# One packed input transfer, a LayerNorm in three batches, 18 products on zeros, and a new order for every engine

## The chip, the cores and the metric

The kernel runs on all 8 cores of one Trainium2 chip, as one program with different data on each core. The cores sit on two dies, 0 to 3 and 4 to 7. The metric is the device time of the slowest core in microseconds (us). The cores exchange nothing: each one computes its own 128 of the 1024 tokens and redoes what the tokens share (LayerNorm, keys and values of all tokens).

## The reference

One block over 1024 tokens of width 256, batch 1. In short:

```python
xn = layernorm(x)                                 # 1024 x 256, eps 1e-5
q, k, v = xn @ Wq, xn @ Wk, xn @ Wv               # 8 heads, each with two halves of 16 for q and k, 32 for v
o1 = softmax(causal(q1 @ k1.T / 4)) @ v           # differential attention
o2 = softmax(causal(q2 @ k2.T / 4)) @ v
o = o1 - lam * o2                                 # lam from four vectors of 16, plus lambda_init
s = (rms_norm(o) * g * (1 - lambda_init)) @ Wo
# mixture of experts: 16 experts of width 176 in 4 groups, best 2 groups, best 4 experts of them; 2 shared experts
cw = routing weights from sigmoid(xn @ gate.T) and a bias
y = sum_e cw[:, e] * ((silu(xn @ w1[e]) * (xn @ w3[e])) @ w2[e])  +  the same for the shared experts without weight
out = x + s * silu(y)
```

## The kernel before, in words

Every core holds every eighth token as its "own" 128 tokens (`xo`) and all 1024 tokens as 8 tiles of 128 (`xn`). Five engines run lists of named parts. `ORDER` holds one list each for TensorE (`pe`), ScalarE (`act`), VectorE (`dve`) and GpSimd (`pool`); a part is a function of the same name in the block of each engine that takes part in it. Semaphores join them, so an order decides what stands behind what on an engine, and nothing else. Products that must be exact are made as three products of a high and a low half (`three`, lines 252 to 254).

The front: SyncE issues all input transfers in one fixed sequence: two pairs of token tiles, the constants `c_early`, the own tokens, Wk, the other two pairs, Wq, the router's `gw`, the small vectors `vec`, and then the expert weights with Wv among them. TensorE starts with `WARM` = 34 products on a tile of zeros (line 369), whose output nobody reads. VectorE takes the LayerNorm moments of tiles 0 to 3 (line 616) and of the own tokens (line 621), adds up the variances (lines 625, 627), GpSimd takes the power -0.5 (line 813, five columns at once), and VectorE refines it with four small steps (lines 631, 632, 639, 640). `ORDER["dve"]` puts `wk_parts` (line 650, the low half of Wk, which waits for Wk and ScalarE's high half, line 510) before these steps. VectorE normalises tiles 0 and 2 (line 644) and the own tokens (line 646), ScalarE tiles 1 and 3 (line 506). TensorE transposes tiles 0 to 3 (line 333), then the own tokens (line 375), ScalarE copies the latter out (line 518), and TensorE makes the queries (line 384) and the keys of the first 512 tokens (lines 348 to 356). Tiles 4 to 7 form the second LayerNorm batch.

The middle: 7 attention steps (`scores`, `maxima`, `exponentials`, `combine`, `transpose`) are interleaved with 9 expert units (`split_up`, `up`, `tanh`, `hidden`, `hidden_t`, `down`). Scores of step s wait for the exponentials of step s - 1, `transpose` for `combine` (line 764 on VectorE), `up` of unit u for `hidden` of unit u - 1 and for the low half of its weights, which GpSimd makes (line 835, 16 times). The routing weights (`route_scores` to `route_weights`, lines 721 to 744) are ten small VectorE operations that `hidden` of unit 1 waits for; `set_apart` (line 829) spreads the queries over block rows on GpSimd.

The tail: `weighted_sum`, the head variance, `spread`, the last `down`, `output`, and three VectorE operations before the store.

## Time and profile before

| | value |
|---|---|
| median of 3 runs | 90.3 us (89.87 to 90.36) |
| the profiled execution | 90.17 us, of which the slowest core's span is 88.4 us |
| spans of the 8 cores | 87.5 to 88.4 us |
| granted TensorE clock | 1.000 on seven cores, 0.997 on one |
| TensorE busy | 81.4 us, 92% of the span, 643 products |
| VectorE busy | 61.7 us, 70% |
| ScalarE busy | 49.1 us, 56% |
| GpSimd busy | 44.4 us, 50% |
| transfers | 12.40 MB, mean 140 GB/s |
| the chain that ended last | 80% TensorE, 9% VectorE, 4% issue, 3% ScalarE |

The spans are counted from the first to the last instruction of a core; 1.8 us of the execution lie around the slowest one. Of the 81.4 us that TensorE is busy, 10.4 us are the 34 products on zeros. "PEld" is TensorE's weight load, which overlaps its products.

### The profile page before, as it was taken

To read this page: it belongs to the slowest core of one execution; us is meant where nothing else is said; L and a number is where in the kernel's file an instruction comes from. 1 tells how busy PE (TensorE), PEld (TensorE's weight loads), DVE (VectorE), ACT (ScalarE), POOL (GpSimd) and SP (SyncE) were. 2 spreads that over 40 slices of the span, in tenths; PEclk is the share of its full clock that TensorE was granted. 3 is DMA by queue.
4 is the path that set the end of the run, shared out by engine and by line. 5 is a ranking of instruction groups with operands and counts; after the bars stand their busy time and mean duration, and the time that the engine had idled before them with its cause. 6 is when DMAs were issued, how large, how long until landed. Compare 5 with 4: busy or idle time off the path is not lost.

```text
span 88.4 us, 1776 instructions; the slowest of 8 cores (87.5 to 88.4 us)
## 1 busy us (share of the span) xinstructions
PE 81.4 (92%) x643; PEld 65.7 (74%) x643; DVE 61.7 (70%) x154; ACT 49.1 (56%) x113; POOL 44.4 (50%) x37
## 2 busy tenths in 40 slices
PE   4999989999999999999999998699999979999950
PEld 1334457887897899899889976689899957998630
DVE  0263599899989998899598659857756395564450
ACT  5000267798442569954998897348845962331210
POOL 3025004009999991998608968008867087007000
PEclk9999999999999999999999999999999999999999
DMA  0948999999999600000393900873000000000001
GB/s 4 323 91 273 293 285 363 301 320 328 290 297 351 282 38 0 0 7 0 103 396 94 389 31 4 319 227 124 0 0 0 7 0 0 7 0 0 0 0 59
DMA packets 4727, 12.40 MB, mean 140 GB/s; under 512 B 912, under 2 KB 1392, under 8 KB 4720
## 3 DMA queue, kind: packets, MB, share of 16 engines
q1 hardware_dynamic: 4720, 12.30, 42.7%
q8 instruction: 5, 0.08, 0.4%
q14 instruction: 2, 0.02, 0.1%
HBM read 12.16 MB, written 0.13 MB: 139 GB/s over the span
## 4 chain that ended last, share of the span: by engine, by line
PE 80%; DVE 9%; issue 4%; ACT 3%; POOL 1%; ACTq 0%; DVEq 0%; POOLq 0%
PE ps L252 12%; PE ps L369 12%; PE ps L253 11%; PE ps L254 11%; PE ps L452 9%; PE ps L434 4%; DVE probs L764 3%; PE ps L310 3%; PE ps L443 2%; PE ps L348 2%; PE ps L333 2%; PE ps L352 2%; PE ps L356 2%; PE ps L466 2%; ACT probs L558 2%
## 5 line engine op out<-in xcount | busy, mean ns | idle before, releaser
L835 POOL TENSOR_TENSOR up_lo<-up_w,up_hi 128x704 fp32r<-128x704 f32 x16 | 29.2, 1833 | 15.2 <-ACT up_hi L591 15.2
L709 DVE TENSOR_REDUCE negmax<-ps 128x1 f32<-128x1024 f32 (+7 forms) x16 | 11.8, 753 | 3.1 <-PE ps L406 3.1
L558 ACT ACTIVATE probs<-ps,negmax 128x1024 f32<-128x1024 f32 (+7 forms) x16 | 11.8, 745 | 3.5 <-DVE negmax L709 3.5
L591 ACT ACTIVATE up_hi<-up_w 128x704 fp32r<-128x704 f32 x16 | 12.8, 797 | 1.6 <-PE ps L254 1.6
L452 PE MATMUL ps<-down_w,hid_t 128*128 128x256 f32 (+1 forms) x50 | 12.6, 385 | 0.0
L252 PE MATMUL ps<-up_hi,xo_hi 128*128 128x352 f32 x32 | 11.8, 369 | 0.1
L369 PE MATMUL ps<-zeros 128*128 128x512 bf16 x34 | 10.4, 482 | 1.3 <-POOL zeros L815 1.3
L764 DVE SCALAR_TENSOR_TENSOR probs<-probs,coef 128x1024 f32<-128x1024 f32 (+7 forms) x8 | 10.5, 1322 | 0.2
L673 DVE SCALAR_TENSOR_TENSOR th<-th,ps 128x176 f32<-128x176 f32 x18 | 6.0, 332 | 6.4 <-ACT th L538 6.3
L253 PE MATMUL ps<-up_lo,xo_hi 128*128 128x352 f32 x32 | 10.3, 323 | 0.0
L254 PE MATMUL ps<-up_hi,xo_lo 128*128 128x352 f32 x32 | 10.3, 322 | 0.0
L452 PEld LDWEIGHTS ps<-down_w,hid_t 128*128 128x128 f32 (+1 forms) x50 | 8.9, 190 | 1.1 <-ACT hid_t L583 0.2
L369 PEld LDWEIGHTS ps<-zeros 128*128 128x128 bf16 x34 | 4.0, 119 | 7.3 <-issue 3.8
L538 ACT ACTIVATE th<-ps 128x176 f32<-128x176 f32 x18 | 5.6, 320 | 6.1 <-PE ps L254 6.1
L252 PE MATMUL ps<-k_hi,qb_hi 128*128 128x512 f32 (+3 forms) x24 | 8.9, 372 | 0.0
L253 PE MATMUL ps<-k_lo,qb_hi 128*128 128x512 f32 (+3 forms) x24 | 8.3, 346 | 0.0
L254 PE MATMUL ps<-k_hi,qb_lo 128*128 128x512 f32 (+3 forms) x24 | 8.3, 344 | 0.0
L434 PE MATMUL ps<-c_early,probs 128*128 128x128 f32 x36 | 5.9, 276 | 1.8 <-DVE probs L764 1.8
L675 DVE SCALAR_TENSOR_TENSOR hid<-th,route,ps 128x176 f32<-128x176 f32 x16 | 6.4, 398 | 0.6
L252 PEld LDWEIGHTS ps<-up_hi,xo_hi 128*128 128x128 f32 x32 | 6.1, 190 | 0.5 <-DVE hid L675 0.4
L581 ACT ACTIVATE hid_t<-ps 128x384 f32<-128x384 f32 (+1 forms) x9 | 4.1, 456 | 3.7 <-PE ps L443 3.6
L253 PEld LDWEIGHTS ps<-up_lo,xo_hi 128*128 128x128 f32 x32 | 6.1, 190 | 0.1
(124 smaller groups left out, 161.8 us busy)
## 6 DMA issues: line engine op xcount, KB each, us to landing
up_w<-w SPq DMA_DIRECT2D x9, 704.0 KB, 10.5
down_w<-w SPq DMA_DIRECT2D x6, 384.0 KB, 7.7
probs<-xk SPq DMA_DIRECT2D x4, 256.0 KB, 4.9
down_w<-w SPq DMA_DIRECT2D x3, 256.0 KB, 9.4
wraw<-wk SPq DMA_DIRECT2D x1, 256.0 KB, 6.5
wraw<-wq SPq DMA_DIRECT2D x1, 256.0 KB, 7.3
wraw<-wv SPq DMA_DIRECT2D x1, 256.0 KB, 9.1
wraw<-wo SPq DMA_DIRECT2D x1, 256.0 KB, 13.1
```

The lines of the kernel that those rows point to most:

```text
L252: nc.tensor.matmul(out_ps, a_hi, b_hi, start=first, stop=False)
L253: nc.tensor.matmul(out_ps, a_hi, b_lo, start=False, stop=False)
L254: return nc.tensor.matmul(out_ps, a_lo, b_hi, start=False, stop=last)
L369: nc.tensor.matmul(bank(3), zeros[:, 0:P], zeros[:, :], start=True, stop=True)
L434: last = nc.tensor.transpose(bank(B_T, P, j % 4 * P), probs[:, s % 2, 0, j * P:(j + 1) * P], ident)
L452: last = nc.tensor.matmul(bank(B_ACC, E), hid_t[0:m, u % 2, n], down_w[0:m, u % SLOTS, n], start=u == 0 and n == 0, stop=m == LAST)
L558: last = nc.scalar.activation(probs[:, s % 2, c, first * P:first * P + w], ps[:, base:base + w], ACT.Exp, bias=negmax[:, a, c:c + 1], accu ...
L591: nc.scalar.activation(up_hi[:, u % 2, kh], up_w[:, u % SLOTS, kh], ACT.Copy).then_inc(s_uphi, 1)
L675: nc.vector.scalar_tensor_tensor(hid[:, (u % RING * 2 + e) * INTER:(u % RING * 2 + e + 1) * INTER], th[:, e], weight, bank(B_UP + e, INTER ...
L709: last = nc.vector.tensor_reduce(negmax[:, a, c:c + 1], ps[:, base:base + (a + 1) * P], axis=X, op=ALU.max, negate=True)
L764: last = nc.vector.scalar_tensor_tensor(p1, p2, coef[:, a, 1:2], p1, ALU.mult, ALU.add)
L835: pool.tensor_tensor(out=up_lo[:, u % 2, kh], in0=up_w[:, u % SLOTS, kh], in1=up_hi[:, u % 2, kh].bitcast(F32), op=ALU.subtract).then_inc( ...
```

## The change

Six inputs (own tokens, `c_early`, `c_late`, `gate_t`, `vecs` and what they held) are laid side by side on the host into one array of 653 floats per partition, `packed`, and fetched by one transfer instead of five. SyncE gets an order list like the other engines: packed comes third, Wv and Wk follow, the third pair of tokens, Wq, the fourth pair. The 34 products on zeros become 18. The LayerNorm has three batches instead of two: tiles 0 to 3, the own tokens by themselves, tiles 4 to 7. Tile 3 is normalised by VectorE instead of ScalarE (`BY_ACT`). `wk_parts` stands behind both normalisations on VectorE; the moments of tiles 4 to 7 are parts of their own. `keys` makes the products with the high half of x for both halves of the heads first, and those with its low half last. The queues of TensorE, ScalarE, VectorE and GpSimd are laid anew from end to end. The number of real products, activations and vector operations stays the same but for one more set of the four small refining steps, one more bn/variance step and one more power. The diff, cut (what is left out is renaming, and lists that go on in the same way):

```diff
-WARM = 34
+WARM = 18
+BATCHES = ((0, 4), (4, 1), (5, 4))
+BY_ACT = (1, 5, 7)
...
+    "sp": listed("""
+        x 0, x 1, packed, weight 2, weight 1, x 2, weight 0, x 3, up 0, up 1, down 0, up 2, down 1, up 3, up 4, down 2, up 5, down 3, down 4,
+        weight 3, down 5, up 6, up 7, down 6, down 7, up 8, down 8
+    """),
     "pe": listed("""
-        x_transposed 0, own, queries, keys 0, x_transposed 1, up 0 0, logits, up 0 1, keys 1, values_in 0, values_in 1, scores 0 0, scores 0 1,
...
+        own, x_transposed 0, queries, keys 0, logits, up 0 0, values_in 0, x_transposed 1, up 0 1, values_in 1, keys 1, values_in 2, scores 0 0,
+        hidden_t 0, up 1 0, scores 0 1, up 1 1, scores 1 0, values_in 3, scores 1 1, scores 2 0, transpose 0 0, down 0, transpose 0 1, up 2 0,
+        hidden_t 1, up 2 1, scores 2 1, scores 3 0, transpose 1 0, down 1, transpose 1 1, up 3 0, hidden_t 2, scores 3 1, transpose 2 0, up 3 1,
+        transpose 2 1, scores 4 0, up 4 0, down 2, hidden_t 3, scores 4 1, up 4 1, transpose 3 0, down 3, up 5 0, transpose 3 1, scores 5 0, up 5 1,
+        scores 5 1, hidden_t 4, weighted_sum 0 0, down 4, scores 6 0, transpose 4 0, up 6 0, up 6 1, hidden_t 5, scores 6 1, down 5, up 7 0,
+        transpose 5 0, weighted_sum 0 1, transpose 6 0, up 7 1, weighted_sum 1 0, weighted_sum 1 1, hidden_t 6, up 8 0, variance, up 8 1,
+        hidden_t 7, down 6, hidden_t 8, down 7, spread, down 8, output 0, output 1
     """),
     "act": listed("""
-        wk_parts, normalise 0, own, x_transposed 0, queries, normalise 1, keys 0, x_transposed 1, wv_parts, tanh 0 0, split_up 1 0, logits, lambda,
...
+        wv_parts, wk_parts, normalise 0, own, x_transposed 0, queries, logits, normalise 1, split_up 1 0, x_transposed 1, tanh 0 0, values_in 0,
+        tanh 0 1, keys 0, lambda, values_in 1, split_up 1 1, split_up 2 0, keys 1, exponentials 0 0, values_in 2, split_up 2 1, hidden_t 0,
+        exponentials 0 1, tanh 1 0, exponentials 1 0, values_in 3, split_up 3 0, tanh 1 1, transpose 0 0, split_up 3 1, transpose 0 1,
+        exponentials 1 1, hidden_t 1, exponentials 2 0, tanh 2 0, tanh 2 1, split_up 4 0, transpose 1 0, exponentials 2 1, transpose 1 1,
...
     "dve": listed("""
-        wk_parts, normalise 0, moments 1, x_transposed 0, normalise 1, lambda_dots, queries, keys 0, x_transposed 1, hidden 0 0, lambda,
...
+        moments 0, moments 1, variances 0, moments_own, variances 1, normalise_own, normalise 0, wk_parts, moments 2, x_transposed 0, queries,
+        moments 3, variances 2, normalise 1, lambda_dots, route_scores, x_transposed 1, hidden 0 0, lambda, keys 0, hidden 0 1, keys 1, maxima 0 0,
+        route_groups, route_experts, route_weights, maxima 0 1, maxima 1 0, combine 0, hidden 1 0, hidden 1 1, maxima 1 1, maxima 2 0, combine 1,
+        maxima 2 1, maxima 3 0, hidden 2 0, hidden 2 1, combine 2, hidden 3 0, maxima 3 1, hidden 3 1, maxima 4 0, combine 3, maxima 4 1,
+        hidden 4 0, hidden 4 1, maxima 5 0, combine 4, maxima 5 1, hidden 5 0, hidden 5 1, maxima 6 0, hidden 6 0, combine 5, maxima 6 1,
+        hidden 6 1, combine 6, l_eps, hidden 7 0, heads_out 0, heads_out 1, squares, hidden 7 1, variance, hidden 8 0, hidden 8 1, factors, spread
     "pool": listed("""
-        split_up 1 0, split_up 1 1, set_apart 0 0, split_up 2 0, split_up 2 1, set_apart 0 1, split_up 3 0, split_up 3 1, split_up 4 0,
-        split_up 4 1, split_up 5 0, split_up 5 1, split_up 6 0, split_up 6 1, split_up 7 0, split_up 7 1, split_up 8 0, split_up 8 1
+        roots 0, roots 1, own, wv_parts, constants, roots 2, split_up 1 0, set_apart 4 0, set_apart 4 1, split_up 1 1, split_up 2 0, split_up 2 1,
+        set_apart 0 0, split_up 3 0, split_up 3 1, split_up 4 0, split_up 4 1, set_apart 0 1, split_up 5 0, split_up 5 1, split_up 6 0,
+        split_up 6 1, split_up 7 0, split_up 7 1, split_up 8 0, split_up 8 1
     """),
...
-        c_early = sb("c_early", [P, C_EARLY])
-        c_late = sb("c_late", [P, C_LATE])
-        vec = sb("vec", [P, V_ALL])
-        gw = sb("gw", [P, KH, EXPERTS])
...
-            tokens(0)
-            tokens(1)
-            sp.dma_start(c_early[:, :], early).then_inc(d_early, 16)
-            sp.dma_start(xo_raw[:, :], xo).then_inc(d_xo, 16)
-            sp.dma_start(wraw[:, 1], wk).then_inc(d_wk, 16)
-            tokens(2)
-            tokens(3)
-            sp.dma_start(wraw[:, 0], wq).then_inc(d_wq, 16)
-            sp.dma_start(gw[:, :, :], gate_t).then_inc(d_gate, 16)
-            sp.dma_start(vec[:, :], vecs).then_inc(d_vec, 16)
...
+            def packed_in():
+                sp.dma_start(pack[:, :], packed).then_inc(d_pack, 16)
+
+            def weight(n):
+                sp.dma_start(wraw[:, n], (wq, wk, wv, wo)[n]).then_inc((d_wq, d_wk, d_wv, d_wo)[n], 16)
+
+            parts = {"x": tokens, "packed": packed_in, "weight": weight, "up": unit_up, "down": unit_down}
+            for part, *n in ORDER["sp"]:
+                parts[part](*n)
...
-                for c in range(2):
-                    dims = slice(c * P, (c + 1) * P)
+                def pair(c, w, x, first, last):
                     for kh in range(KH):
                         if c == 0 and ch == 0:
-                            pe.wait_ge(s_xhi, kh + 1)
-                        nc.tensor.matmul(bank(2 * c + ch), wk_hi[:, kh, dims], xn_hi[:, kh, cols], start=kh == 0, stop=False)
-                    for kh in range(KH):
-                        if c == 0 and ch == 0 and kh == 0:
-                            pe.wait_ge(s_wklo, 1)
-                        nc.tensor.matmul(bank(2 * c + ch), wk_lo[:, kh, dims], xn_hi[:, kh, cols], start=False, stop=False)
-                    for kh in range(KH):
-                        if c == 0 and ch == 0:
-                            pe.wait_ge(s_xlo, kh + 1)
-                        last = nc.tensor.matmul(bank(2 * c + ch), wk_hi[:, kh, dims], xn_lo[:, kh, cols], start=False, stop=kh == KH - 1)
-                    last.then_inc(s_k, 1)
+                            pe.wait_ge(s_xlo if last else s_xhi, kh + 1)
+                        m = nc.tensor.matmul(bank(2 * c + ch), w[:, kh, c * P:(c + 1) * P], x[:, kh, cols], start=first and kh == 0,
+                                             stop=last and kh == KH - 1)
+                    return m
+
+                for c in range(2):
+                    pair(c, wk_hi, xn_hi, True, False)
+                    if c == 0 and ch == 0:
+                        pe.wait_ge(s_wklo, 1)
+                    pair(c, wk_lo, xn_hi, False, False)
+                for c in range(2):
+                    pair(c, wk_hi, xn_lo, False, True).then_inc(s_k, 1)
 
             def logits():
-                pe.wait_ge(d_gate, 16)
...
-            def normalise(batch):
-                first, tiles = ((0, 5), (5, 4))[batch]
+            def rstd(batch):
+                first, tiles = BATCHES[batch]
                 dve.wait_ge(s_root, batch + 1)
                 var, root, t = (ln_t[:, n, first:first + tiles] for n in range(3))
                 newton(root, t, var)
                 link(nc.vector.scalar_tensor_tensor(root, t, 1.5, root, ALU.add, ALU.mult))
-                nc.vector.scalar_tensor_tensor(ln_t[:, 3, first:first + tiles], mv[:, first:first + tiles, 0], -1.0, root,
-                                               ALU.mult, ALU.mult).then_inc(s_rstd, 1)
-                for i in (4 * batch, 4 * batch + 2):
+                return nc.vector.scalar_tensor_tensor(ln_t[:, 3, first:first + tiles], mv[:, first:first + tiles, 0], -1.0, root, ALU.mult, ALU.mult)
+
+            def normalise(half):
+                rstd(2 * half).then_inc(s_rstd, 1)
+                for i in (v for v in range(4 * half, 4 * half + 4) if v not in BY_ACT):
                     f = stat(i)
                     nc.vector.tensor_scalar(xn[:, i], xn[:, i], mv[:, f, 0:1], ln_t[:, 1, f:f + 1], ALU.subtract, ALU.mult).then_inc(s_xn_v, 1)
-                if batch == 0:
-                    nc.vector.tensor_scalar(xo_n[:, :], xo_raw[:, :], mv[:, OWN, 0:1], ln_t[:, 1, OWN:OWN + 1], ALU.subtract, ALU.mult).then_inc(s_own, 1)
+
+            def normalise_own():
+                link(rstd(1))
+                nc.vector.tensor_scalar(xo_n[:, :], xo_raw[:, :], mv[:, OWN, 0:1], ln_t[:, 1, OWN:OWN + 1], ALU.subtract, ALU.mult).then_inc(s_own, 1)
 
             def wk_parts():
                 dve.wait_ge(s_wkhi, 1)
                 nc.vector.tensor_tensor(wk_lo[:, :, :], wraw[:, 1], wk_hi[:, :, :].bitcast(F32), ALU.subtract).then_inc(s_wklo, 1)
 
             nc.vector.memset(tops[:, :], -BIG)
-            moments(0)
...
-            pool.wait_ge(d_early, 16)
-            pool.tensor_copy(ident_bf[:, :], ident).then_inc(s_const, 1)
-            pool.tensor_copy(mask_bf[:, :], mask).then_inc(s_const, 1)
-            for batch, (first, tiles) in enumerate(((0, 5), (5, 4))):
+            def roots(batch):
+                first, tiles = BATCHES[batch]
                 pool.wait_ge(s_var, batch + 1)
                 root(ln_t[:, 1, first:first + tiles], ln_t[:, 0, first:first + tiles], tiles)
 
+            def constants_bf():
+                pool.wait_ge(d_pack, 16)
+                pool.tensor_copy(ident_bf[:, :], ident).then_inc(s_const, 1)
+                pool.tensor_copy(mask_bf[:, :], mask).then_inc(s_const, 1)
+
             heads = hmask.rearrange("p (o h n) -> p o h n", o=1, n=1).to_broadcast([P, 4, HEADS, R])
 
             def set_apart(a0, c):
+                pool.wait_ge(s_qhi, 1)
+                pool.wait_ge(s_qlo, 1)
                 for src, dst in ((q_hi, qb_hi), (q_lo, qb_lo)):
                     pool.tensor_tensor(out=dst[:, c, a0:a0 + 4], in0=src[:, c, a0 * R:(a0 + 4) * R].rearrange("p (a o r) -> p a o r", o=1, r=R)
                                        .to_broadcast([P, 4, HEADS, R]), in1=heads, op=ALU.mult).then_inc(s_qb, 1)
```

## Rows read from the trace of the kernel before

**Rows 1.** Spans by core, of the fastest and of the slowest core:

```profile
core 3: 87.5 us, clock 1.000
...
core 5: 88.4 us, clock 1.000
```

**Rows 2.** Timeline (start us, us, engine line op tiles), queries on core 3:

```profile
12.47 1.16 PE L384 MATMUL ps<-xo_t,wraw 128*128 128x128 f32 x8 [0.47 <-ACT xo_t L518]
```

**Rows 3.** Chain that ended last (start us, us, what), core 5, its front:

```profile
1.31 10.41 PE ps L369 x34
...
13.38 1.16 PE ps L384 x8
...
16.97 0.46 PE ps L356 x2
...
26.72 0.23 PE ps L252
```

**Rows 4.** Windows, core 5: stretch, length, PE, PEld, DVE, ACT, POOL busy, clock, DMA:

```profile
14.30:20.70 6.40, 6.40 (x36) 4.98 (x34) 5.95 (x18) 5.09 (x11) 1.45 (x2) 1.00 1.02 320
...
26.50:35.00 8.50, 8.50 (x54) 7.33 (x54) 7.91 (x15) 5.09 (x10) 6.63 (x5) 1.00 0.47 175
...
55.00:60.00 5.00, 4.05 (x25) 3.69 (x26) 3.33 (x7) 2.20 (x6) 0.28 (x2) 1.00 0.81 270
...
70.00:75.00 5.00, 4.14 (x84) 3.43 (x82) 4.15 (x10) 2.75 (x7) 3.53 (x2) 1.00 0.00 0
```

**Rows 5.** Timeline of core 5, LayerNorm and Wk:

```profile
6.25 0.43 DVE L621 BATCH_NORM_STATS2 stats<-xo_raw 128x6 f32<-128x256 f32 x1 [0.79 <-DMA xo_raw<-xo]
...
7.45 1.18 POOL L813 TENSOR_TENSOR ln_t<-ln_t,power 128x5 f32<-128x5 f32 x1 [1.93 <-DVE ln_t L627]
...
9.05 0.63 ACT L510 ACTIVATE wk_hi<-wraw 128x512 fp32r<-128x512 f32 x1 [7.03 <-DMA wraw<-wk]
...
9.71 0.69 DVE L650 TENSOR_TENSOR wk_lo<-wraw,wk_hi 128x512 fp32r<-128x512 f32 x1 [2.35 <-ACT wk_hi L510]
10.32 0.16 DVE L631 TENSOR_TENSOR ln_t<-ln_t 128x5 f32<-128x5 f32 x1
...
10.99 0.73 DVE L644 TENSOR_SCALAR probs<-probs,mv,ln_t 128x256 f32<-128x256 f32 x2
...
11.63 0.41 DVE L646 TENSOR_SCALAR xo_n<-xo_raw,mv,ln_t 128x256 f32<-128x256 f32 x1
...
12.95 0.38 ACT L518 ACTIVATE xo_t<-ps 128x256 f32<-128x256 f32 x1 [0.75 <-PE ps L375]
```

**Rows 6.** Timeline of core 7, moments of the own tokens:

```profile
7.67 0.43 DVE L621 BATCH_NORM_STATS2 stats<-xo_raw 128x6 f32<-128x256 f32 x1 [2.67 <-DMA xo_raw<-xo]
```

**Rows 7.** Timeline of core 2, weight loads (one for each product):

```profile
3.43 0.15 PEld L369 LDWEIGHTS ps<-zeros 128*128 128x128 bf16 x1 [0.28 <-issue]
3.85 5.79 PEld L369 LDWEIGHTS ps<-zeros 128*128 128x128 bf16 x27 [0.28 <-issue]
10.96 0.94 PEld L333 LDWEIGHTS ps<-c_early,probs 128*128 128x128 f32 x8 [1.32 <-issue]
```

**Rows 8.** Timeline of core 5, where its weight loads on zeros turn faster:

```profile
7.25 3.98 PEld L369 LDWEIGHTS ps<-zeros 128*128 128x128 bf16 x19 [0.26 <-issue]
```

**Rows 9.** Timeline of core 5, VectorE and GpSimd around the routing:

```profile
26.02 3.37 POOL L835 TENSOR_TENSOR up_lo<-up_w,up_hi 128x704 fp32r<-128x704 f32 x2
26.13 1.63 DVE L731 TENSOR_TENSOR tops<-route 128x16 f32<-128x16 f32 x1
...
32.01 1.37 DVE L744 TENSOR_SCALAR route<-route 128x16 f32<-128x16 f32 x1
```

**Rows 10.** Timeline of core 5, the stall at 55 us:

```profile
53.48 2.42 DVE L764 SCALAR_TENSOR_TENSOR probs<-probs,coef 128x640 f32<-128x640 f32 x1
...
55.95 0.66 PE L434 MATMUL ps<-c_early,probs 128*128 128x128 f32 x4 [1.03 <-DVE probs L764]
```

**Rows 11.** Timeline of core 5, the last head spread:

```profile
82.36 0.44 PE L485 MATMUL ps<-c_early,f_rep 128*128 128x128 f32 x2 [0.19 <-DVE f_rep L789]
```

More of the change, by code:

```diff
@@ L84, in stat, with normed @@
     return i if i < OWN else i + 1
+def normed(i):
+    return sum((v in BY_ACT) == (i in BY_ACT) for v in range(i + 1))
 def groups(s):
@@ L97 @@
 ORDER = {
+    "sp": listed("""
+        x 0, x 1, packed, weight 2, weight 1, x 2, weight 0, x 3, up 0, up 1, down 0, up 2, down 1, up 3, up 4, down 2, up 5, down 3, down 4,
+        weight 3, down 5, up 6, up 7, down 6, down 7, up 8, down 8
+    """),
     "pe": listed("""
-        x_transposed 0, own, queries, keys 0, x_transposed 1, up 0 0, logits, up 0 1, keys 1, values_in 0, values_in 1, scores 0 0, scores 0 1,
-        values_in 2, hidden_t 0, up 1 0, scores 1 0, up 1 1, values_in 3, scores 1 1, transpose 0 0, scores 2 0, up 2 0, down 0, transpose 0 1,
@@ L106 @@
     """),
     "act": listed("""
-        wk_parts, normalise 0, own, x_transposed 0, queries, normalise 1, keys 0, x_transposed 1, wv_parts, tanh 0 0, split_up 1 0, logits, lambda,
-        split_up 1 1, keys 1, tanh 0 1, values_in 0, values_in 1, exponentials 0 0, split_up 2 0, tanh 1 0, values_in 2, hidden_t 0,
-        exponentials 0 1, split_up 2 1, tanh 1 1, exponentials 1 0, values_in 3, split_up 3 0, exponentials 1 1, transpose 0 0, transpose 0 1,
-        split_up 3 1, hidden_t 1, exponentials 2 0, tanh 2 0, transpose 1 0, tanh 2 1, exponentials 2 1, split_up 4 0, transpose 1 1, split_up 4 1,
@@ L117 @@
+        hidden_t 7, hidden_t 8
     """),
     "dve": listed("""
[L119 to L122 removed]
@@ L149, in copies_before, with build @@
     return max((n + 1 for n, p in enumerate(TURNS[:TURN[part]]) if turn_bank(p) == turn_bank(part)), default=0)
-def build(nc, xk, xo, wq, wk, wv, wo, gate_t, vecs, early, late, w13, w2, w2_last, out):
+def build(nc, xk, packed, wq, wk, wv, wo, w13, w2, w2_last, out):
     ctx = ExitStack()
@@ L475, in variance @@
                 pe.wait_ge(s_sq, 1)
[L476 removed]
                 for g in range(2):
[L478 removed]
+                    last = nc.tensor.matmul(bank(2, 4, 4 * g), sq[:, g], mean, start=False, stop=g == 1)
                 last.then_inc(s_vps, 1)
@@ L503, in normalise @@
                 act.wait_ge(s_rstd, batch + 1)
-                for i in (4 * batch + 1, 4 * batch + 3):
+                for i in (v for v in BY_ACT if v // 4 == batch):
                     f = stat(i)
@@ L616, in moments, with variances @@
                     last = nc.vector.bn_stats(stats[:, stat(i)], xn[:, i])
-                return last
+                link(last)
             def moments_own():
-                dve.wait_ge(d_xo, 16)
-                return nc.vector.bn_stats(stats[:, OWN], xo_raw[:, :])
-            def variances(first, tiles):
+                dve.wait_ge(d_pack, 16)
+                link(nc.vector.bn_stats(stats[:, OWN], xo_raw[:, :]))
+            def variances(batch):
+                first, tiles = BATCHES[batch]
                 for f in range(first, first + tiles):
@@ L912 @@
     for core in range(CORES):
-        early, late = constants(core)
-        maps.append({**shared, "xo": lay(rows[:, core]), "early": early, "late": late})
-    names = ["xk", "xo", "wq", "wk", "wv", "wo", "gate_t", "vecs", "early", "late", "w13", "w2", "w2_last"]
+        packed = np.concatenate([rows[:, core], constants(core), gate_t, vecs], 1)
+        maps.append({**shared, "packed": lay(packed)})
+    names = ["xk", "packed", "wq", "wk", "wv", "wo", "w13", "w2", "w2_last"]
     nc = bacc.Bacc("TRN2", target_bir_lowering=False, num_devices=CORES)
```

108 lines of the change are left out of this document (40 added, 68 removed).

## The prediction

> **What bounds the kernel now.** I read the cores first [rows 1]: spans of 87.5 to 88.4 us, so no core is disturbed, and the slowest, core 5, decides. Then the chain that ended last [rows 3] and the busy time by stretch [rows 4]. The reader should see three things. First, 10.4 us of products on zeros open the chain and the queries start at 13.38 us; from there to the end TensorE is nearly always busy: 6.40 of 6.40 us, 8.50 of 8.50, with two holes, 4.05 of 5.00 us between 55 and 60, and 4.14 of 5.00 between 70 and 75 [rows 4]. So the kernel is a start-up of 13.4 us and then 75 us of TensorE work with 1.8 us of holes. Second, a start-up that ends earlier moves the end by as much: core 3 starts its queries at 12.47 [rows 2] and has a span of 87.5; core 5 starts at 13.38 and has 88.4 [rows 1, 3]. The rest is 75.0 us in both. Third, behind TensorE stands VectorE: 5.95 of 6.40 us and then 7.91 of 8.50 us busy [rows 4]. Until 35 us it has hardly any room to be late.
>
> What the zeros do: each of the 34 has 512 columns. On core 2 the weight loads follow each other at 0.43 us until 3.85 us and at 0.21 us from there (27 in 5.79 us) [rows 7]; on core 5 the change comes at 7.25 us (19 in 3.98 us) [rows 8]. 512 columns in 0.43 us are 1.2 GHz, in 0.21 us 2.4 GHz. The profile's clock column reads 1.00 in all of this, so here the level must be read from the spacing.
>
> **The front.** On core 5 the own tokens are in at 6.25 us, the root on GpSimd is done at 7.45 + 1.18 = 8.63, but VectorE goes on only at 10.32, since the low half of Wk stands ahead of it and Wk lands at 9.05 [rows 5]. The change puts that behind both normalisations. Worked out for core 5: moments of tiles 0 to 3 end ahead of 6.1; variance and root of their batch run on GpSimd to about 7.3 (1.2 us for one root). The packed transfer brings all that lay ahead of the own tokens and 66 KB more; I take it as landed when these are now, 6.25 us. Own moments 0.43, variance about 0.3: 7.0; the second root waits for the first and takes another 1.0 (bounds 0.2 and 1.18: no row has a single column, and 1.18 is five columns): 8.3. Four small steps of about 0.2 each, from 10.32 to 10.99 with overlap in the row, make 0.75; normalisation of the own tokens 0.41: 9.5. Batch 0 follows: 0.75 and three tiles at 0.73/2 each: 11.3. ScalarE now waits for Wv and then for Wk, with one more weight (256 KB, about 0.9 us at the rate of the front) and 66 KB ahead: Wk at 10.0, its high half to 10.7, one tile to 11.2, the copy of the own tokens 0.38 to 11.6. Queries then start at 11.9 behind the transposes, 1.5 us ahead of today's 13.38. On core 7 the own tokens come at 7.67 us [rows 6], 1.4 later, and the same sum gives 12.7 to 12.9; the slowest core counts, so the front gains 0.6 (0 to 1.5).
>
> **What the front's gain meets.** The second half of LayerNorm loses: its moments now stand behind Wk's low half, the low half of x and the queries, its root on GpSimd behind Wv's low half. I get its normalisation at 18.5 us on core 5 instead of about 16.7. TensorE doesn't wait: logits, up 0 0 and values_in 0 stand before the transposes. The first scores (26.72 today [rows 3]) come at about 26.9, with values_in 2 (12 products of 0.12 us, 1.4 us) done more. Then VectorE has all routing parts except the first between the first maximum and the second. These are ten tiny operations, but two of them took 1.63 and 1.37 us beside GpSimd's subtraction (line 835, 3.37 us for two), where the like take 0.16 [rows 5, 9]. GpSimd is busy through this stretch in the new order too (6.63 of 8.50 us today [rows 4]). I take 3.7 us for the three parts (bounds 2.0 and 5.3). Exponentials 0 1 then end at 35.8, scores 1 1 waits for them from 34.6 on: a hole of 1.1, and another of 0.4 at scores 2 0. So of core 5's lead of 1.5 us, 0.5 is left at 40 us, and of the slowest core's 0.6 likewise about 0.2 (bounds -1.2 and +0.6). I take 0.2.
>
> The Trainium skill, SBUF — State Buffer, "Who interferes with whom", says that a VectorE instruction with two SBUF inputs and a GpSimd instruction that reads SBUF share a port, and that the second to issue is blocked until the first ends. The 1.63 us agree for line 731; by the page alone every tiny operation with two inputs could cost up to a whole subtraction, and the hole would be the wider of my bounds.
>
> **The middle.** At 55.95 us transpose 3 0 waits 1.03 us for combine 3, whose line 764 took 2.42 us for 640 columns beside GpSimd [rows 10]. The new TensorE order puts up 4 1 (six products of 0.16 us, 0.96 us) between scores 4 1 and this transpose. That covers nearly all: gain 0.9 (bounds -0.5, where up 4 1 itself must wait for hidden 3 1, and 1.0). The hole at 70 to 75 us (0.86) is the wait of transpose 6 0 for the last combine. The new order has hidden_t 5 and up 6 1 ahead of scores 6 1, so less work is left to cover combine 6; ScalarE has less ahead of exponentials 6 0. I leave it where it is: 0 (bounds -1.0 and +0.8).
>
> **The tail.** hidden_t 7 and down 6 now stand behind up 8 1, and down 7 behind hidden_t 8. So 1.6 us of work cover tanh and hidden of the last half unit, and 1.3 us more cover the factors that spread waits for (0.19 us at spread today [rows 11], and as much again in small waits before it). Gain 0.4 (0 to 0.8).
>
> **Zeros, transfers, keys.** 18 zeros end at 8.1 us on core 5 and at 6.5 on core 2 instead of 11.7 and about 10; they are off the chain on their own, since the queries wait for LayerNorm; by themselves they give 0. Four transfers fewer save SyncE some issue time, but the data behind them are bound by their rate: 0. The order in keys lets eight products run before the low half of x is wanted: cover, 0. The extra steps (0.75 + 0.3 us of VectorE, one root) are in the sums.
>
> **Sum**, against the profiled execution of 90.17 us (0.13 below the median of 90.3): 90.17 - 0.2 - 0.9 - 0.4 = 88.7; on the median's footing 88.8.
>
> **Rivals.** (1) The lead survives. If the routing parts take 2.0 us, the hole at 35 us is gone, the whole 0.6 of the front stays, and the last hole closes by 0.7: 90.3 - 0.6 - 0.9 - 0.4 - 0.8 = 87.6, down to 86.8 where the packed transfer lands sooner. For it: small rows of five transfers become long rows of one. Against: VectorE's stretches are full. Chance 0.24.
> (2) Slower: the clock. On core 2 the zeros now end at 6.5 us and the first real products behind the transposes come at about 12; today's longest idle stretch there is 1.32 us, and the clock stays up through it [rows 7]. The new one is three to five us with ten short transposes in it. If the array falls back to 1.2 GHz, queries and first keys (1.16 us and 2.9 us of work [rows 3]) take 8.1 us instead of 4.05. Of these 4.05 us some 1.5 fall into the holes at 35 us: 88.8 + 2.5 = 91.3; it decides from the point where the clock stays low beyond the queries, 1.5 us of cold work. One core of eight is enough. Chance 0.24. The Trainium skill, TensorE: Matmul & The Clock Gate, Part 1, says that the half rate is the default and that an idle stretch brings it back; by that rule this rival is the likely one on the cores that turn fast early. The trace of before shows the rise on every core and no fall.
> (3) Nothing: the holes at 55 and 72 us move elsewhere, as they come from VectorE beside GpSimd and not from TensorE's order: 90.3 - 0.2 - 0.4 + 0.4 = 90.1. Chance 0.17.
> The forecast, 88.8 (88.0 to 89.7), has 0.35.
>
> **How the numbers follow.** Faster by over 0.5% (below 89.85): forecast and rival 1, 0.59. Within 0.5%, about what a measurement can tell from no change: 0.17. Slower: 0.24. The range reaches from rival 1's 86.8 to rival 2's 91.3.
>
> **What would show it.** Right: queries start at 11.9 to 12.9 us on all cores, the second normalisation ends near 18.5, TensorE waits for exponentials near 35 us, transpose 3 0 hardly waits, a hole before transpose 6 0 stays, spread doesn't wait. Rival 1: no hole at 35. Rival 2: queries and first keys at 0.46 us per product of 512 columns in place of 0.23, on the cores that turned fast early. I am wrong if the packed transfer lands after 8 us, if GpSimd's third root delays tiles 4 to 7 beyond 20 us, or if the expert weights come late, as they now queue in another order.

## The result, and the profile after

The changed kernel takes 87.8 to 87.9 us in the two runs compared (the profiled execution 87.83, its slowest span 85.6), against 90.1 for the kernel before beside it: a ratio of 0.975, 95% interval 0.9725 to 0.9773, or -2.3 us. The ratios, here and below, leave out executions in which two cores of a die ran at about 0.83 of the clock (three of the changed kernel's six, 97 to 98 us) and those over 1.5% above the fastest of the same kernel (one of the changed kernel's, 89.29 us, whose cores 2 and 4 had a mean clock of 0.961).

The slowest span fell by more than the time, from 88.4 to 85.6 us. The time that lies around it is 2.2 us here and was 1.8 before, and this 0.4 us is lost. Why is not known.

First the cores, where [rows 1] had 87.5 to 88.4 us at full clock:

```profile
core 0: 84.0 us, clock 1.000
core 1: 85.4 us, clock 0.980
core 2: 85.2 us, clock 0.980
core 3: 85.6 us, clock 0.980
core 4: 85.6 us, clock 0.980
core 5: 84.9 us, clock 0.980
core 6: 84.1 us, clock 1.000
core 7: 83.9 us, clock 1.000
```

Two groups: three cores at full clock, 83.9 to 84.1 us, and five at a mean of 0.980, 84.9 to 85.6 us. Something costs those five about 1.3 us. The windows of core 3 place it (stretch, length, busy time of PE, PEld, DVE, ACT and POOL, granted clock, DMA share, GB/s):

```profile
8.00:10.00 2.00, 0.00 (x0) 0.00 (x0) 1.16 (x7) 1.26 (x2) 0.55 (x1) 1.00 1.00 285
12.00:13.00 1.00, 1.00 (x7) 1.00 (x6) 0.99 (x3) 0.44 (x1) 0.99 (x2) 0.50 1.10 344
13.00:14.00 1.00, 1.00 (x7) 1.00 (x6) 0.74 (x2) 0.65 (x2) 1.00 (x1) 0.50 1.00 307
16.00:17.00 1.00, 1.00 (x6) 0.79 (x6) 0.36 (x4) 0.00 (x0) 0.53 (x1) 1.00 0.96 314
```

TensorE has nothing to do from 8 to 10 us, and is granted 0.50 (1.2 GHz) from 12 to 14. Core 0 has nothing to do from 7.77 to 9.97 us either, but its clock stays at 1.00, with eleven products in the microsecond in which core 3 made seven:

```profile
12.00:13.00 1.00, 1.00 (x11) 0.95 (x9) 0.94 (x4) 0.82 (x2) 1.00 (x2) 1.00 1.06 349
```

The chain of core 4 shows what the idle stretch waits for (start us, us, what):

```profile
1.63 5.90 DMA pack<-packed
7.56 0.44 DVE stats L623
...
8.47 0.56 POOL ln_t L808
...
9.84 0.41 DVE xo_n L653
...
10.92 0.34 DVE probs L649
11.39 1.82 PE ps L337 x8
13.21 1.71 PE ps L387 x8
14.92 2.81 PE ps L351 x12
```

Where [rows 3] had 10.41 us of zeros, the packed transfer now stands, then the moments, the root and both normalisations. The products on zeros have left the chain. Eight transposes (line 337) take 1.82 us here and 1.09 on core 0, the queries (line 387) 1.71 and 0.89 (in the timeline, which counts to the end of the last product, 1.92 and 1.06).

Behind this, TensorE of core 4 has no hole where [rows 4] had two:

```profile
26.50:35.00 8.50, 8.50 (x52) 7.25 (x51) 6.41 (x20) 4.35 (x9) 4.79 (x4) 1.00 0.45 147
55.00:60.00 5.00, 5.00 (x32) 4.53 (x31) 2.64 (x7) 3.04 (x9) 2.94 (x2) 1.00 0.92 240
70.00:75.00 5.00, 5.00 (x151) 4.54 (x150) 3.46 (x13) 2.24 (x6) 2.01 (x2) 1.00 0.01 3
```

VectorE is busy 6.41 us of the first stretch, where [rows 4] had 7.91. Why it has this room is best read at the routing, which the prediction took for its tightest place (timeline of core 4: start us, us, engine line op tiles):

```profile
31.76 0.17 DVE L726 TENSOR_TENSOR tops<-route 128x16 f32<-128x16 f32 x1
...
33.08 0.23 DVE L739 TENSOR_SCALAR route<-route 128x16 f32<-128x16 f32 x1
...
33.66 1.71 POOL L835 TENSOR_TENSOR up_lo<-up_w,up_hi 128x704 fp32r<-128x704 f32 x1 [3.71 <-ACT up_hi L593]
```

Line 726 is the former 731, which took 1.63 us in [rows 9]; line 739 is the former 744, which took 1.37. From line 723 at 31.09 to the end of line 739 at 33.31, the routing behind the first maximum takes 2.2 us, not the 3.7 of the prediction. GpSimd stands idle there: its pair of subtractions ended at 29.95 and the next begins at 33.66, since ScalarE makes the high half of unit 2's second part only behind `values_in 2`.

The Trainium skill, SBUF — State Buffer, "Who interferes with whom", has it that a VectorE instruction with two SBUF inputs contends with a GpSimd instruction that reads SBUF. The trace agrees for line 731 (1.63 us beside GpSimd, 0.17 alone). Line 744 has one tile in its row and was slowed too (1.37 us beside GpSimd, 0.23 alone).

The same holds for the last `combine` (timeline of core 4; `combine` is line 759, formerly 764):

```profile
68.62 1.69 POOL L835 TENSOR_TENSOR up_lo<-up_w,up_hi 128x704 fp32r<-128x704 f32 x1 [2.39 <-ACT up_hi L593]
...
70.38 0.75 DVE L759 SCALAR_TENSOR_TENSOR probs<-probs,coef 128x256 f32<-128x256 f32 x2
...
71.43 0.55 PE L437 MATMUL ps<-pack,probs 128*128 128x128 f32 x3
...
71.89 1.70 POOL L835 TENSOR_TENSOR up_lo<-up_w,up_hi 128x704 fp32r<-128x704 f32 x1 [1.58 <-ACT up_hi L593]
```

Before, this pair took 2.22 us beside a subtraction, and transpose 6 0 waited 0.73 us for it (timeline of core 5 before):

```profile
70.69 1.70 POOL L835 TENSOR_TENSOR up_lo<-up_w,up_hi 128x704 fp32r<-128x704 f32 x1 [2.58 <-ACT up_hi L591]
70.72 2.22 DVE L764 SCALAR_TENSOR_TENSOR probs<-probs,coef 128x256 f32<-128x256 f32 x2
...
72.99 0.55 PE L434 MATMUL ps<-c_early,probs 128*128 128x128 f32 x3 [0.73 <-DVE probs L764]
```

Now it runs between two subtractions, 0.75 us, and nobody waits.

A last reading separates front and rest. The first scores start at 26.56 us on core 5 before, 26.68 on core 0 and 28.30 on core 4 after. From there to the end it is 61.8 us before (88.4 - 26.56), and 57.3 after on both cores (84.0 - 26.68, 85.6 - 28.30). Of the 4.5 us, 1.44 is `values_in 2`, now ahead of the scores. So the rest has become 3.1 us shorter, and is the same on warm and cold cores; what the clock costs is all ahead of the first scores.

### The profile page after: what moved, and what is told of

It is laid out like the page before. It is cut to its first block, busy times and chain, and to the rows that moved or that the text cites. A ratio compares the mean times of both kernels' runs of the same rounds, so it can differ in the third digit from the quotient of the medians.

```text
span 85.6 us, 1747 instructions; the slowest of 8 cores (83.9 to 85.6 us)
## 1 busy us (share of the span) xinstructions
PE 77.2 (90%) x627; PEld 65.4 (76%) x627; DVE 58.5 (68%) x160; ACT 48.7 (57%) x112; POOL 43.5 (51%) x38
## 4 chain that ended last, share of the span: by engine, by line
PE 83%; DMA 7%; DVE 4%; SPq 1%; issue 1%; POOL 1%; DVEq 0%
PE ps L266 14%; PE ps L267 13%; PE ps L268 13%; PE ps L455 13%; DMA pack<-packed 7%; PE ps L351 6%; PE ps L437 5%; PE ps L446 3%; PE ps L337 3%; PE ps L469 3%; PE ps L314 3%; PE ps L387 2%; PE ps L409 1%; PE ps L494 1%; SPq L275 1%
## 5 line engine op out<-in xcount | busy, mean ns | idle before, releaser
L835 POOL TENSOR_TENSOR up_lo<-up_w,up_hi 128x704 fp32r<-128x704 f32 x16 | 27.8, 1749 | 19.5 <-ACT up_hi L593 19.5
L759 DVE SCALAR_TENSOR_TENSOR probs<-probs,coef 128x1024 f32<-128x1024 f32 (+7 forms) x8 | 10.2, 1282 | 0.2
L808 POOL TENSOR_TENSOR ln_t<-ln_t,power 128x4 f32<-128x4 f32 (+1 forms) x3 | 2.6, 864 | 8.5 <-DVE ln_t L630 8.5
L372 PE MATMUL ps<-zeros 128*128 128x512 bf16 x18 | 5.7, 489 | 1.3 <-POOL zeros L810 1.3
L574 ACT ACTIVATE at_a<-ps 128x512 f32<-128x512 f32 (+3 forms) x8 | 4.1, 518 | 4.0 <-PE ps L437 3.8
L268 PEld LDWEIGHTS ps<-up_hi,xo_lo 128*128 128x128 f32 x32 | 6.0, 188 | 0.0
```

Source lines behind the costliest of these rows:

```text
L268: return nc.tensor.matmul(out_ps, a_lo, b_hi, start=False, stop=last)
L372: nc.tensor.matmul(bank(3), zeros[:, 0:P], zeros[:, :], start=True, stop=True)
L759: last = nc.vector.scalar_tensor_tensor(p1, p2, coef[:, a, 1:2], p1, ALU.mult, ALU.add)
L835: pool.tensor_tensor(out=up_lo[:, u % 2, kh], in0=up_w[:, u % SLOTS, kh], in1=up_hi[:, u % 2, kh].bitcast(F32), op=ALU.subtract).then_inc( ...
```

## The experiments

Each was timed beside the kernel before; ratios are to it. Four come from adding to or taking from the zeros, the others from moving parts between the two kernels. In the hybrids parts of one kernel's lists are carried over into the other's.

**1. The changed kernel with 34 products on zeros.**

```diff
-WARM = 18
+WARM = 34
```

> The changed kernel with 34 products on zeros again. Theory A (the 18 products leave an idle stretch in which the clock falls on the cores whose zeros turned fast early, 5 of 8 in the profiled execution, and that costs them about 1.3 us: 84.9 to 85.6 us of span against 83.9 to 84.1): all eight cores keep a mean clock of 1.00, queries take 1.06 us on each, no core is above 85.0 us unless its zeros end after 11.5 us, and the time is 86.5 to 87.2 us, ratio to the kernel before 0.96 to 0.97. Rival (the spread of the spans comes from when the packed transfer lands, and 34 zeros only stand in the way of the first transposes): 87.9 us or more, up to 89, with the same spread of spans.

Measured: 87.25 us median, ratio 0.963 (0.956 to 0.970), against 0.975 with 18. A longer repetition beside experiment 11 gives 86.98 us and 0.966 (0.963 to 0.968). Zeros that delay the front (the own transposes start at 10.2 to 11.5 us instead of 9.6 to 10.6, right behind the last zeros on every core) win 0.8 to 1.1 us. The clock is not held in every execution: three of the four here took 86.9 to 87.4 us, the fourth 90.95, with core 5 at a mean clock of 0.981 and a span of 88.8; no trace of it was kept. The five executions of experiment 12 have none like it. The cores:

```profile
core 0: 83.7 us, clock 1.000
core 1: 84.5 us, clock 1.000
...
core 5: 83.5 us, clock 0.997
```

The queries take 1.06 us on every core (in the timeline). The spans still differ by 1.5 us, but the group at 0.980 is gone: the clock is the cause of the two groups.

**2. The changed kernel with 26.**

```diff
-WARM = 18
+WARM = 26
```

> The changed kernel with 26 products on zeros: on a core that turns fast early they end at about 8.3 us, on a late one at 9.9, just ahead of the own tokens. Theory A: the idle stretch is down to about 2 us, the clock stays at 1.00 on all cores, nothing stands in the way, 86.2 to 86.9 us, the best of 18, 26 and 34. Rival (landing of the packed transfer): as with 18, 87.8 us.

Measured: 88.42 us, ratio 0.978 (0.972 to 0.983), no gain on 18. The expectation of a best value in the middle fell. Cores 1, 3, 4 and 5 still fall to a mean of 0.980 (their spans are 85.6 to 86.4, the others' 83.3 to 84.5). On those four the zeros ended at 8.4 to 9.3 us, on the others at 9.5 to 10.0. Core 4 fell after an idle stretch of only 1.29 us (9.31 to 10.60). A number that suits the mean core leaves others uncovered, and the slowest core is the metric.

**3. The kernel before with 18 products on zeros.**

```diff
-WARM = 34
+WARM = 18
```

> The kernel before with 18 products on zeros, nothing else. Theory A: zeros end at 6.5 to 8.1 us, the first transposes come at about 11, so the clock falls on several cores, queries and first keys run at half rate there, and the time is 91 to 92.5 us (1 to 2 us over before). Rival (zeros were not needed that long): 90.1 us, within 0.5% of before.

Measured: 92.65 us, ratio 1.024 (1.019 to 1.028), +2.1 us. By itself this edit of the change is a loss: mean clocks are 0.956 to 0.981 on all eight cores.

**4. The changed kernel with GpSimd busy in the routing** (ScalarE's list):

```diff
-        ..., split_up 2 0, keys 1, exponentials 0 0, values_in 2, split_up 2 1, hidden_t 0,
+        ..., split_up 2 0, keys 1, split_up 2 1, exponentials 0 0, values_in 2, hidden_t 0,
```

> The changed kernel with one part moved on ScalarE: the high half of weights 2 1 ahead of exponentials 0 0 instead of behind values_in 2, so that GpSimd subtracts while VectorE does the routing parts. In the changed kernel GpSimd is idle then (29.9 to 33.7 us) and the ten routing operations take 2.1 us. Theory B (they were short because GpSimd was idle; my prediction took 3.7 us): they take 3.5 to 4.5 us again, TensorE stalls about 1 to 1.8 us ahead of scores 1 1 or 2 0, and the time rises by 0.8 to 1.8 us over the changed kernel. Rival (the slack behind them takes it up): routing longer, time within 0.3 us.

Measured: 90.2 us median, ratio 0.995 (0.992 to 0.998), so +1.8 us on the changed kernel. The timeline of core 3, GpSimd and then the routing on VectorE:

```profile
28.49 5.05 POOL L835 TENSOR_TENSOR up_lo<-up_w,up_hi 128x704 fp32r<-128x704 f32 x3
33.49 1.07 POOL L829 TENSOR_TENSOR qb_hi<-q_hi,pack 128x512 fp32r<-128x512 f32 x1
...
34.05 0.55 DVE L725 TENSOR_SCALAR route<-tops 128x4 f32<-128x4 f32 x1
34.63 0.98 DVE L726 TENSOR_TENSOR tops<-route 128x16 f32<-128x16 f32 x1
```

The routing takes 3.4 us (33.58 to 37.00) instead of 2.2, and TensorE waits once for exponentials, 0.6 us here and 0.6 to 1.2 us over the cores: the price that the prediction gave to the new order, in a kernel made to pay it. The profiled execution took 91.08 us, more than the median, and three of its mean clocks lie below 0.980; core 3 (0.962) stands at 0.50 from 12 to 18 us, ahead of the routing. So some of the 1.8 us is clock. The cores that kept the full clock tell the two apart: in the executions compared their spans are 84.5 to 85.6 us, mean 85.0, against 83.3 to 84.4, mean 83.9, in the changed kernel. By this estimate some 1.2 us are the routing's.

**5. New front, old order behind it.** The changed kernel with 34 zeros, and the lists of the kernel before from the first scores on.

```diff
-WARM = 18
+WARM = 34
 ...
-... values_in 2, scores 0 0, hidden_t 0, up 1 0, scores 0 1, up 1 1, scores 1 0, ...
+... scores 0 0, scores 0 1, values_in 2, hidden_t 0, up 1 0, scores 1 0, up 1 1, ...
...
```

> The changed kernel with 34 zeros, and with the queues of the kernel before from the first scores on (parts that the new front already did are left out of them): packed transfer, three batches and the new start, but the old middle and tail. With 34 zeros the whole change measured 0.963 of before, 3.3 us. Theory C (start and rest are worth what their holes say, separately: the old rest has 0.95 + 0.86 us of holes and some 0.4 us at the end, the new rest has none): this kernel keeps the old holes and gains only the start's share, 0.8 to 1.3 us, ratio 0.985 to 0.991. Rival (the old rest was held up by VectorE and the start's gain is lost in it): 0.995 to 1.003.

Measured: 91.1 us in two of the four executions, ratio 1.010 (1.007 to 1.013). Slower than before, which neither theory had. The other two took 93.9 and 94.5 us. The first of these was profiled: seven of its cores have spans of 88.4 to 89.3 us, and core 5 has 91.5, for a reason told under experiment 7. Core 3 of it:

```profile
26.00:35.00 9.00, 8.34 (x51) 6.89 (x50) 8.11 (x19) 4.69 (x12) 5.30 (x5) 1.00 0.41 136
...
55.00:60.00 5.00, 3.97 (x25) 3.25 (x24) 3.86 (x7) 1.89 (x6) 0.75 (x1) 1.00 0.86 222
70.00:75.00 5.00, 4.13 (x83) 3.42 (x82) 4.17 (x10) 3.29 (x11) 3.51 (x2) 1.00 0.01 3
```

The old holes are back (4.05 and 4.14 of 5.00 in [rows 4]), and here is the new one that the prediction expected, 0.66 us before 35, with VectorE 8.11 of 9.00 busy. It is one wait for exponentials of 0.6 to 0.7 us on each core; the prediction had 1.1 and 0.4. Its picture is right in kind for this hybrid, and not for the change.

**6. Old front, new order behind it.** The kernel before up to the first scores, with its five transfers, two batches and 34 zeros; from there the changed kernel's lists.

```diff
-... scores 0 0, scores 0 1, values_in 2, hidden_t 0, up 1 0, scores 1 0, up 1 1, ...
+... values_in 2, scores 0 0, hidden_t 0, up 1 0, scores 0 1, up 1 1, scores 1 0, ...
...
```

> The kernel before (34 zeros, five small transfers, two batches, old start), with the changed queues from the first scores on. Theory C: 2.0 to 2.5 us faster, ratio 0.972 to 0.978, TensorE without holes between 15 us and the tail. Rival (the new rest only works because the new start has values_in 2 and GpSimd's work done before; with the old start new holes open at 35 us, as I predicted for the change): under 1 us faster, ratio 0.99 or more.

Measured: 86.97 us, ratio 0.964 (0.961 to 0.966), -3.3 us, as much as experiment 1 with the new front. Core 7:

```profile
55.00:60.00 5.00, 5.00 (x32) 4.65 (x32) 2.60 (x8) 3.47 (x9) 2.94 (x2) 1.00 0.95 234
70.00:75.00 5.00, 5.00 (x154) 4.73 (x153) 3.20 (x11) 2.64 (x8) 1.70 (x1) 1.00 0.02 3
```

The new order from the first scores on, with `values_in 2` ahead of them, gives the whole gain. Packed transfer, three batches and the new front order together add nothing that can be measured in the time. They weren't tried one by one.

The traces do show the new front ahead, but experiment 1 hides part of it, since its zeros end only as the own transposes start. The first scores start at 27.3 to 27.8 us here, at 26.2 to 27.7 in experiment 1, and at 26.5 to 26.7 on the three cores of the changed kernel that kept their clock. Against this, the time around the slowest span is 1.7 to 1.8 us here and 2.1 to 2.2 in experiment 1.

**7. The kernel before with `up 4 1` moved** ahead of transpose 3 0, the edit to which the prediction gave 0.9 us:

```diff
-        up 4 0, scores 4 1, transpose 3 0, down 3, transpose 3 1, up 4 1, scores 5 0, up 5 0,
+        up 4 0, scores 4 1, up 4 1, transpose 3 0, down 3, transpose 3 1, scores 5 0, up 5 0,
```

> The kernel before with one part moved on TensorE alone: up 4 1 from behind transpose 3 1 to ahead of transpose 3 0, where TensorE waits 1.03 us for combine 3. Prediction step: the wait is covered, 0.9 us faster, ratio 0.990. Rival (the hole moves: six products less stand before scores 5 0 and behind it, and VectorE's 2.42 us operation still delays the next maximum): 0.997 to 1.003 and a new wait of like size within 10 us.

Measured: 91.82 us, ratio 1.018 (1.015 to 1.021): slower. The hole it aims at is closed (core 0: 4.96 of 5.00 us busy from 55 to 60), and cores 2 to 6 are 86.2 to 87.2 us where they were 87.5 to 88.4. But on cores 0, 1 and 7 the last `combine`, which begins with a subtraction of GpSimd as before, meets the next as well; on cores 2 to 6 it takes 2.2 us as before. Timeline of core 0, then its windows:

```profile
69.10 1.70 POOL L835 TENSOR_TENSOR up_lo<-up_w,up_hi 128x704 fp32r<-128x704 f32 x1 [2.58 <-ACT up_hi L591]
71.03 1.67 POOL L835 TENSOR_TENSOR up_lo<-up_w,up_hi 128x704 fp32r<-128x704 f32 x1 [0.23 <-ACT up_hi L591]
...
69.12 3.72 DVE L764 SCALAR_TENSOR_TENSOR probs<-probs,coef 128x256 f32<-128x256 f32 x2
...
72.90 0.55 PE L434 MATMUL ps<-c_early,probs 128*128 128x128 f32 x3 [2.26 <-DVE probs L764]
```

```profile
71.00:72.00 1.00, 0.00 (x0) 0.00 (x0) 1.00 (x2) 0.00 (x0) 0.97 (x1) 1.00 0.00 0
75.00:76.00 1.00, 1.00 (x16) 0.67 (x18) 0.00 (x0) 0.17 (x1) 0.00 (x0) 0.50 0.00 0
76.00:77.00 1.00, 1.00 (x64) 0.99 (x56) 0.41 (x2) 0.53 (x2) 0.00 (x0) 0.50 0.00 0
```

Two operations that take 0.75 us alone take 3.72, TensorE stands 2.26 us, and behind that the clock is granted at 0.50. Core 7 has the hole without the fall of the clock and ends at 88.4; cores 0 and 1 have both and end at 90.0 and 89.9. So the hole costs 1.2 to 2.2 us against the other cores, the clock another 1.5.

Which cores meet the second subtraction hangs on hundredths of a microsecond: it follows the first after 0.23 to 0.24 us on these three cores, after 0.26 to 0.27 on the five others, and by the mean clocks of 0.981 it is other cores in the other executions. The old order can fall into it too. On core 5 of experiment 5 the pair took 3.73 us:

```profile
71.15 3.73 DVE L762 SCALAR_TENSOR_TENSOR probs<-probs,coef 128x256 f32<-128x256 f32 x2
...
73.06 1.67 POOL L838 TENSOR_TENSOR up_lo<-up_w,up_hi 128x704 fp32r<-128x704 f32 x1 [0.24 <-ACT up_hi L596]
...
74.93 0.90 PE L440 MATMUL ps<-pack,probs 128*128 128x128 f32 x3 [2.26 <-DVE probs L762]
```

There too the clock is at 0.50 behind the hole, from 76 to 78 us.

**8. The changed kernel with the own tokens last.** 24 zeros; both vector engines normalise tiles 0 to 3 first, Wk lands ahead of Wv, and key products fill the time until the own tokens are ready.

```diff
-WARM = 18
+WARM = 24
...
-        own, x_transposed 0, queries, keys 0, logits, up 0 0, values_in 0, x_transposed 1, up 0 1,
+        x_transposed 0, keys_high 0, own, keys_low 0, queries, up 0 0, logits, up 0 1, x_transposed 1,
...
```

> A version meant to beat both: 24 zeros; VectorE and ScalarE normalise tiles 0 to 3 as soon as their root is there (7.1 us) and ahead of the own tokens, which wait for the packed transfer (7.2 to 8.3 us); Wk comes ahead of Wv; TensorE transposes tiles 0 to 3 first, makes the eight key products with x high, then the own transposes, the four with x low, and then the queries. Theory D (the changed kernel's start hangs on the packed transfer, own moments, a second root and own normalisation in a row, 7.56 to 10.3 us on its slowest core): first transposes at about 9 us instead of 11.0 to 11.7, queries and first keys both done at about 14.6 us instead of 16.1, no idle stretch in which the clock falls, 1.0 to 1.5 us faster than the changed kernel with 34 zeros: 85.6 to 86.2 us, ratio 0.948 to 0.955. Rival (the start is bound by data and VectorE anyway): within 0.5 us of the changed kernel with 34 zeros, ratio 0.96.

Measured: 86.86 us, ratio 0.963 (0.960 to 0.965), the same as experiment 1. The clock stays up with 24 zeros, real work now beginning at 9.44 us, but two waits eat what that wins (core 4):

```profile
11.26 0.90 PE L355 MATMUL ps<-xn_hi,wk_hi 128*128 128x512 f32 x2 [0.78 <-ACT xn_hi L540]
```

The second is 0.62 us before the second transposes, for their normalisation. No transfer stands in the chain of core 4 here: it goes from the zeros (to 9.61 us) over the transposes and ScalarE's copy to VectorE, which makes the low half of x (1.29 us) and only then normalises the own tokens.

**9. The kernel before with two moves.** The edit of experiment 7, and ScalarE's parts for unit 8 laid around the last `combine`:

```diff
-        exponentials 6 0, exponentials 6 1, split_up 8 0, tanh 6 1, tanh 7 0, transpose 5 0, split_up 8 1, transpose 6 0, hidden_t 6,
+        exponentials 6 0, split_up 8 0, exponentials 6 1, tanh 6 1, tanh 7 0, transpose 5 0, transpose 6 0, split_up 8 1, hidden_t 6,
...
```

> The kernel before with up 4 1 moved as in the last experiment, and ScalarE's high halves of the last unit moved off combine 6: split_up 8 0 from behind exponentials 6 1 to ahead of it, split_up 8 1 behind transpose 6 0. Theory E (the hole in front of transpose 6 0 is made by GpSimd's subtractions standing beside combine 6, whose two operations of 256 and 128 columns took 2.22 to 3.72 us there and 0.75 us in the changed kernel, where GpSimd is idle): combine 6 takes under 1.2 us, the wait of 0.7 or 2.3 us is gone or under 0.3 us, the clock stays up on all cores, and the time is 1.6 to 2.2 us below before, ratio 0.976 to 0.982. Rival (the moves only shift the collision to another VectorE operation, and the wait stays): ratio 0.990 or more.

Measured: 88.39 us, ratio 0.980 (0.978 to 0.982), -1.8 us, and 3.4 us below experiment 7. TensorE waits for a `combine` on none of the eight cores. Core 6:

```profile
70.28 0.75 DVE L766 SCALAR_TENSOR_TENSOR probs<-probs,coef 128x256 f32<-128x256 f32 x2
...
72.98 1.69 POOL L837 TENSOR_TENSOR up_lo<-up_w,up_hi 128x704 fp32r<-128x704 f32 x1 [2.52 <-ACT up_hi L593]
```

The same `combine` is back at 0.75 us, between two subtractions. From 55 to 60 TensorE is busy 4.96 us, from 70 to 75 it is 4.87.

**10. The kernel before with the new tail.** `weighted_sum 1` ahead of `hidden_t 6`, down 6 and 7 each behind a later `hidden_t`, the head sums on VectorE ahead of hidden 7 1:

```diff
-        weighted_sum 1 1, down 6, up 8 0, hidden_t 7, variance, up 8 1, down 7, hidden_t 8, spread, down 8, output 0, output 1
+        weighted_sum 1 1, hidden_t 6, up 8 0, variance, up 8 1, hidden_t 7, down 6, hidden_t 8, down 7, spread, down 8, output 0, output 1
...
```

> The kernel before with the changed order of its tail alone: weighted sums of the second half ahead of hidden_t 6, down 6 behind up 8 1 and hidden_t 7, down 7 behind hidden_t 8, and the like on ScalarE and VectorE. Theory F (the tail's small waits, 0.4 us in my prediction, up to 0.8): 0.4 to 0.9 us faster, ratio 0.990 to 0.996. Rival (nothing waits there that counts): within 0.2 us. The old and the new middle both stay as before, so the hole at 72 us stays.

Measured: 89.43 us, ratio 0.992 (0.989 to 0.995), -0.7 us. No wait at spread is left; the two waits for `combine` stay (1.7 us together on core 4).

**11. Experiment 8 with the second normalisation earlier** on VectorE, ScalarE and GpSimd, and **12. experiment 1 again** beside it, in five rounds each.

```diff
-        moments 3, variances 2, queries, lambda_dots, hidden 0 0, normalise 1, route_scores, x_transposed 1, lambda, keys 0,
+        moments 3, variances 2, queries, lambda_dots, normalise 1, hidden 0 0, route_scores, x_transposed 1, lambda, keys 0,
...
```

> The version with the own tokens later, with two of its own holes closed: VectorE's second normalisation no longer stands behind hidden 0 0 (0.6 us of waiting ahead of the second transposes), and the third root stands ahead of the bf16 constants on GpSimd. Theory (what is won at the start passes to the end, as TensorE has no hole behind 20 us): 0.5 to 0.7 us under the changed kernel with 34 zeros, run beside it; ratio 0.955 to 0.959. Rival: equal, 0.963.

> The changed kernel with 34 zeros again, on the chip of this call, so that it can be set against the version with the own tokens later and the moves on the kernel before: ratio 0.963 as on the other chip, 86.7 to 87.3 us.

Measured: 86.80 us, ratio 0.962 (0.959 to 0.964), and 86.98 us, ratio 0.966 (0.963 to 0.968). Their intervals meet at the edge, so the order of the two isn't settled. Both beat the kernel before and the changed kernel by more than their intervals. The wait before the second transposes is still 0.63 us.

## Why the prediction was right or wrong

The forecast was 88.8 us, the result 87.8 to 87.9: faster, as said, and inside the whole range of 86.8 to 91.3, but just below the forecast's own 88.0 to 89.7 and next to rival 1's 87.6. That the number is so near is in part luck: the parts are further off than their sum, as a gain that was sized too small and a loss that was put at 0 cancel.

**The front** (lead of 0.6, of which 0.2 left). On core 5 the queries start at 12.09 us where the prediction worked out 11.9, on core 7 at 11.78 (12.7 to 12.9 was expected), and the root of one column took 0.55 us, not 1.0. The packed transfer landed later than taken: own moments start at 6.87 to 7.88 us over the cores, where 6.25 was the landing assumed for core 5. And queries start at up to 13.44 us (core 1), as late as before: there the transfer landed last (7.88 us) and the clock had fallen, with 1.94 us for the eight transposes that take 1.09 on core 0. The second normalisation ends at 18.7 us on core 5, near the 18.5 worked out. Net effect on the time: nothing that experiments 1 and 6 tell apart.

**Zeros "by themselves give 0".** This step failed. That they leave the chain is right, but they were also what kept the clock up: 0.8 to 1.1 us here (experiments 1 and 12), 2.1 us in the kernel before (experiment 3). Rival 2's mechanism took place, on five cores out of eight, at 1 us instead of the 2.5 it was priced at. Two things made it cheaper: full clock is back by 16 to 17 us on core 3, so only transposes, queries and the first keys were cold, and the rest had become short enough for the result to stay faster. The Trainium skill, TensorE: Matmul & The Clock Gate, Part 1, says that an idle stretch brings back the half rate, which the rows at 0.50 agree with. On which cores it falls isn't explained: core 2 idled 2.11 us before the own tokens' transposes and fell, cores 0 and 6 idled 2.20 and 2.21 and didn't; in experiment 2, core 4 fell after 1.29. The longest idle stretch that the prediction gave for today's core 2, 1.32 us, is that of its weight loads; its products pause for 0.85 us there, and the longest such pause of a core before was 1.15 (core 6), without a fall.

**The routing at 3.7 us, and a hole at 35 us.** Failed, and this gave rival 1 its due. The step took GpSimd's busy time from the old stretch ("busy through this stretch in the new order too") without laying the new GpSimd list against the new ScalarE list. `split_up 2 1` behind `values_in 2` leaves GpSimd idle for 3.71 us just there. Experiment 4 takes the gap away: the routing goes from 2.2 to 3.4 us and a wait for exponentials appears. Experiment 5 shows a hole of the predicted kind under the old order.

**The hole at 55 us, 0.9, by moving up 4 1.** The hole closed, and cores 2 to 6 gained some 1.2 us by it in experiment 7 (87.5 to 88.4 became 86.2 to 87.2). But as a separate term it isn't true: alone the edit costs 1.6 us on the slowest core. In these runs it paid only together with the move that was left at 0.

**The hole at 70 to 75 us, left at 0** (bounds -1.0 and +0.8). Failed on the value, held by the bounds: it closed. The reason given (less cover on TensorE) looked at the wrong engine; what counted was the place of ScalarE's `split_up 8 0` and `8 1`, which set when GpSimd's subtractions run. Both holes together gave 1.8 us (experiment 9), the two amounts the windows had shown.

**The tail, 0.4** (0 to 0.8). The mechanism was right and the size too small: 0.7 (experiment 10).

**The sum.** Predicted for the rest: -0.9 and -0.4, -1.3. Measured: -3.3 (experiment 6), of which -1.8 are the holes and -0.7 the tail. The remaining 0.8 was not separated. With 0 for the front and +0.8 to +1.1 for the clock, 90.1 becomes 87.6 to 87.9. Rival 1's own sum takes 0.8 for the last hole, where its sentence says 0.7; with 0.7 it is 87.7.

Rival 3, the holes moving elsewhere, did not happen to the change, but it is what experiment 7 did.

## What to carry to other kernels

When an order is laid anew, put the lists of all engines side by side at each place where VectorE works on data in SBUF, and see whether GpSimd runs there; here that decided between 0.75 and 3.72 us for the same two operations. A hole closed early moves everything behind it against the other engines, so moves are to be tried in groups as well as alone: one of two lost 1.6 us, both won 1.8. Products on zeros that are off the chain can still be what holds the clock, and their number is to be judged on all cores and several executions, as the length of the idle stretch alone didn't tell which core fell.
